# Both normalisations of the middle batches scaled by ScalarE, with a bias from GpSimd

**Profile.** How to read it: one execution, slowest core, us unless ns; L and a number is a source line. 1 busy time by engine, 2 the same in 40 slices (tenths; PEclk the granted TensorE clock), 3 DMA queues, 4 the chain that set the end, 5 groups by cost and what they waited for, 6 DMA issues and landing times.

```text
span 662.1 us, 13523 instructions
## 1 busy us (share of the span) xinstructions
PE 596.5 (90%) x4954; PEld 497.7 (75%) x4954; DVE 400.0 (60%) x952; ACT 375.7 (57%) x818; POOL 396.1 (60%) x613
## 2 busy tenths in 40 slices
PE   1778999999999999999878999999999999999992
PEld 1444556666656665666467899999999999999992
DVE  5679788888989887787364334334454444433220
ACT  3438787877777775765541554445555454555540
POOL 7303243424556455565456399998878888888223
PEclk9979999999999999998799799999999999999997
DMA  7627666633434232460012824444444434442113
GB/s 248 168 74 179 205 195 182 194 104 102 142 99 120 73 106 82 113 216 34 25 49 80 272 91 108 117 112 112 112 112 83 97 80 104 111 108 46 21 21 39
DMA packets 66419, 75.12 MB, mean 113 GB/s; under 512 B 5912, under 2 KB 61186, under 8 KB 66352
## 3 DMA queue, kind: packets, MB, share of 16 engines
q1 hardware_dynamic: 56048, 60.73, 31.0%
q0 software_dynamic: 9504, 13.00, 11.4%
q10 hardware_dynamic: 800, 0.52, 0.3%
HBM read 31.62 MB, written 22.48 MB: 82 GB/s over the span
## 4 chain that ended last, share of the span: by engine, by line
PE 65%; ACT 9%; issue 6%; DVE 6%; SPq 2%; DMA 1%; ACTq 1%; POOL 0%; another core or an unknown queue 0%; DVEq 0%; POOLq 0%
PE t_bank L1828 21%; PE bank L1843 14%; PE s_bank L1843 7%; PE bank L728 5%; PE t_bank L692 3%; PE t_bank L787 3%; ACT part L1065 2%; ACT pt L1006 2%; SPq L416 2%; PE t_bank L756 2%; PE s_bank L1813 1%; PE t_bank L771 1%; DVE mx L1225 1%; PE bank L740 1%; ACT pt L1004 1%
## 5 line engine op out<-in xcount | busy, mean ns | idle before, releaser
L1790 DVE TENSOR_TENSOR hl<-h,hh 128x384 fp32r<-128x384 f32 x128 | 100.7, 791 | 159.8 <-ACT h L1753 159.8
L579 POOL TENSOR_SCALAR_AFFINE_SELECT pt<-pt 128x256 f32<-128x256 f32 x192 | 82.8, 439 | 146.2 <-ACT pt L1006 114.0
L1750 ACT ACTIVATE hh<-t_bank 128x384 fp32r<-128x384 f32 x128 | 63.0, 492 | 134.7 <-PE t_bank L1828 132.4
L1225 DVE TENSOR_REDUCE mx<-s_bank 128x2 f32<-128x256 f32 (+2 forms) x192 | 122.3, 682 | 27.6 <-PE s_bank L672 26.9
L1703 POOL DMA_INDIRECT out<-yo,xr x48 | 74.8, 1559 | 57.4 <-ACT yo L1761 47.2
L1690 POOL TENSOR_TENSOR wl<-wr,wh 128x256 fp32r<-128x256 f32 x112 | 94.6, 881 | 1.2
L1006 ACT ACTIVATE pt<-t_bank 128x512 f32<-128x512 f32 x128 | 75.4, 604 | 29.7 <-PE t_bank L692 28.3
L1828 PE MATMUL t_bank<-xh,wh 128*128 128x384 f32 x256 | 87.3, 341 | 0.6 <-DVE xl L1784 0.6
L1828 PE MATMUL t_bank<-xl,wh 128*128 128x384 f32 x256 | 86.6, 338 | 0.0
L1828 PE MATMUL t_bank<-xh,wl 128*128 128x384 f32 x256 | 86.5, 338 | 0.0
L692 PE MATMUL t_bank<-qs,ks 98*128 98x384 bf16 (+2 forms) x384 | 75.5, 280 | 4.3 <-ACT pt L1006 2.7
(11 more groups left out here) (210 smaller groups left out, 1343.2 us busy)
## 6 DMA issues: line engine op xcount, KB each, us to landing
wr<-in_w SPq DMA_DIRECT2D x16, 1024.0 KB, 5.4
qs<-part SPq DMA_DIRECT2D x96, 96.0 KB
ks<-part SPq DMA_DIRECT2D x90, 96.0 KB
slot_rows<-empty SPq DMA_DIRECT2D x4, 1560.0 KB, 9.1
xr<-slot_rows SPq DMA_DIRECT2D x16, 390.0 KB, 3.3
wr<-in_x SPq DMA_DIRECT2D x8, 768.0 KB, 5.5
out<-hid SPq DMA_DIRECT2D x8, 384.0 KB
qs<-mT ACTq DMA_DIRECT2D x64, 3.0 KB
```

The lines of the kernel that those rows point to most:

```text
L579: pool.affine_select(out=blocks, in_=blocks, compare_op=ALU.is_ge, fill=0.0, base=0, pattern=[[0, 2], [1, P]], channel_multiplier=-1).then ...
L1225: ins = dve.tensor_reduce(mx[:, p // 2, j, 2 * (p % 2):2 * (p % 2) + 2], pair_region(s_bank, j), AX_X, ALU.max)
L1750: act.activation(hh[:, f, :], h_banks[f % NH], ACT.Gelu_apprx_tanh)
L1790: dve.tensor_tensor(hl[:, f, :], h[f % 2][:, :], hh[:, f, :].bitcast(F32), ALU.subtract).then_inc(hl_done, 1)
```

**Old kernel.**

| | before |
|---|---|
| median of 3 runs | 666.18 us (664.26 to 666.29) |
| the profiled execution | 663.87 us, its span 662.1 us |
| TensorE busy (matmul) | 596.5 us, 90% |
| VectorE busy | 400.0 us, 60% |
| ScalarE busy | 375.7 us, 57% |
| GpSimd busy | 396.1 us, 60% |
| granted TensorE clock, mean | 0.971 |

**Task.**

```python
def _layernorm(x, axis=-1, eps=1e-05):
    m = jnp.mean(x, axis=axis, keepdims=True)
    v = jnp.var(x, axis=axis, keepdims=True)
    return (x - m) / jnp.sqrt(v + eps)
...
    h = _L0_tok_ref(x, ...)                    # colour curve, clipped to 0..1
    h = jnp.concatenate([h, txt], axis=1)
    h = h + _L0_attn_ref(_layernorm(h, axis=-1), W_DKV, W_UK, W_UV, W_UQ, W_O)   # causal, 16 heads of 16
    h = h + _L0_ffn_ref(_layernorm(h, axis=-1), router_w, w1, w2, bias)          # top-2 of 8, capacity 768
```

**Change tried.** For the first norm of batches 2 to 7 and the second norm of batches 0 to 5, ScalarE computes x * rstd + (-mean * rstd) in place of VectorE's (x - mean) * rstd. GpSimd makes the negated mean and its product with the root right behind the root. ScalarE's three tiles stand one behind each of the three exponential units: of pair 2 in odd turns (second norm), of pair 3 in even turns (first norm). VectorE keeps the copy of the token numbers into the row tile, under a semaphore of its own, so that the waits on row_done count three a batch, not four. The norms of the first and last batches that lie outside stay on VectorE.

```diff
 def rstds(b):                                   # GpSimd
     ...
     pool.tensor_tensor(rstd[:, :], ve[:, :], neg_half[:, :], ALU.pow).then_inc(rstd_done, 1)
+    if b >= EARLY:
+        pool.tensor_scalar(fall[:, :], mv[:, :, 0], -1.0, None, ALU.mult).then_inc(lifted, 1)
+        pool.wait_ge(rstd_done, b + 1)
+        pool.wait_ge(lifted, 2 * (b - EARLY) + 1)
+        pool.tensor_tensor(lift[:, :], fall[:, :], rstd[:, :], ALU.mult).then_inc(lifted, 1)
 def rstds2(b):                                  # GpSimd
     ...
+    if b < B - 2:
+        pool.tensor_scalar(fall2[:, :], mv2[:, :, 0], -1.0, None, ALU.mult).then_inc(lifted2, 1)
+        pool.wait_ge(rstd2_done, b + 1)
+        pool.wait_ge(lifted2, 2 * b + 1)
+        pool.tensor_tensor(lift2[:, :], fall2[:, :], rstd2[:, :], ALU.mult).then_inc(lifted2, 1)
 # ScalarE
+        def scaled(b, t):
+            if t == 0:
+                act.wait_ge(lifted, 2 * (b - EARLY) + 2)
+                act.wait_ge(xnT_ps, KC * b)
+            act.activation(xn[:, t, :], hid[:, b, t, :], ACT.Identity, bias=lift[:, t:t + 1],
+                           scale=rstd[:, t:t + 1]).then_inc(xn_done, 1)
+        def scaled2(b, t):
+            q = b % NROW
+            if t == 0:
+                act.wait_ge(lifted2, 2 * b + 2)
+                if b >= NROW:
+                    act.wait_ge(sent[q], 16 * NT * TOPK * (b // NROW))
+            act.activation(row[q][:, t, 0:DIM], hid[:, b, t, :], ACT.Identity, bias=lift2[:, t:t + 1],
+                           scale=rstd2[:, t:t + 1]).then_inc(row_done, 1)
 ...
                 if cur:
                     exps(n, p, 0)
+                if odd and p == 2 and live(b - 1):
+                    scaled2(b - 1, 0)
+                if not odd and p == 3 and live(b + 2):
+                    scaled(b + 2, 0)
 ...                                             # the same behind exps(n, p, 1) and exps(n, p, 2), for tiles 1 and 2
 # VectorE
+        def tag(b):
+            ...
+            dve.tensor_copy(row[q][:, :, DIM:DIM + 1].bitcast(I32),
+                            token[:, NT * b:NT * b + NT].rearrange("p (t o) -> p t o", o=1)).then_inc(row_tag, 1)
                     if p == 2 and live(b - 1):
-                        scaled2(b - 1)
+                        tag(b - 1)
 ...
-                    if p == 3 and live(b + 2):
-                        scaled(b + 2)
```

More of the change, by code:

```diff
@@ L211, in front @@
     rstd = buf("rstd", [P, NT])
+    fall = buf("fall", [P, NT])
+    lift = buf("lift", [P, NT])
     ckvT = buf("ckvT", [P, T], F32R)
@@ L232, in front @@
     rstd2 = buf("rstd2", [P, NT])
+    fall2 = buf("fall2", [P, NT])
+    lift2 = buf("lift2", [P, NT])
     row = [buf(f"row{q}", [P, NT, ROW]) for q in range(NROW)]
@@ L334, in front @@
     row_done = sem("row_done")
+    row_tag = sem("row_tag")
+    lifted = sem("lifted")
+    lifted2 = sem("lifted2")
     rowT_ps = sem("rowT_ps")
@@ L556, in rstds2 @@
             pool.tensor_tensor(rstd2[:, :], ve2[:, :], neg_half[:, :], ALU.pow).then_inc(rstd2_done, 1)
+            if b < B - 2:
[3 more added lines that the diff above has]
+                pool.tensor_tensor(lift2[:, :], fall2[:, :], rstd2[:, :], ALU.mult).then_inc(lifted2, 1)
         def residual(b, t):
-            pool.wait_ge(row_done, (NT + 1) * b + NT + 1)
+            pool.wait_ge(row_done, NT * b + NT)
             pool.tensor_tensor(hid[:, b, t, :], hid[:, b, t, :], bias, ALU.add).then_inc(res_done, 1)
@@ L805, in rows_back @@
         def rows_back(b, c):
-            pe.wait_ge(row_done, (NT + 1) * b + NT)
+            pe.wait_ge(row_done, NT * b + NT)
             if b == B - 2:
@@ L1133, in scalar @@
                     exps(n, p, 1)
+                if odd and p == 2 and live(b - 1):
+                    scaled2(b - 1, 1)
+                if not odd and p == 3 and live(b + 2):
+                    scaled(b + 2, 1)
                 if p == 0 and cur:
@@ L1159, in scalar @@
                     exps(n, p, 2)
+                if odd and p == 2 and live(b - 1):
+                    scaled2(b - 1, 2)
+                if not odd and p == 3 and live(b + 2):
+                    scaled(b + 2, 2)
                 if odd and p == 0 and late(b + 2):
@@ L1332, in variances2 @@
             if b:
-                dve.wait_ge(row_done, (NT + 1) * b)
+                dve.wait_ge(row_done, NT * b)
             for t in range(NT):
                 dve.bn_aggr(mv2[:, t, :], stats2[:, t, :]).then_inc(var2_done, 1)
+        def tag(b):
+            q = b % NROW
+            if b >= NROW:
+                dve.wait_ge(sent[q], 16 * NT * TOPK * (b // NROW))
+            dve.tensor_copy(row[q][:, :, DIM:DIM + 1].bitcast(I32),
+                            token[:, NT * b:NT * b + NT].rearrange("p (t o) -> p t o", o=1)).then_inc(row_tag, 1)
         def scaled2(b):
@@ L1344, in scaled2 @@
                                   ALU.subtract, ALU.mult).then_inc(row_done, 1)
-            dve.tensor_copy(row[q][:, :, DIM:DIM + 1].bitcast(I32),
-                            token[:, NT * b:NT * b + NT].rearrange("p (t o) -> p t o", o=1)).then_inc(row_done, 1)
+            tag(b)
         def keep_logits(b):
@@ L1418, in late_bias @@
         def late_bias(b):
-            dve.wait_ge(row_done, (NT + 1) * b + NT + 1)
+            dve.wait_ge(row_done, NT * b + NT)
             dve.tensor_tensor(hid[:, b, :, :], hid[:, b, :, :],
```

**Outcome.** Run time went up by 6.4%.

| | before | after |
|---|---|---|
| median of 10 runs | 664.68 us | 707.0 us |
| ratio, after to before | | 1.0636 (95% interval 1.0601 to 1.067) |
| span of the profiled execution | 662.1 us | 704.1 us |
| granted TensorE clock, mean | 0.971 | 0.956 |
| ScalarE busy | 375.7 us | 393.5 us |

The account below looks back on a forecast made before the run. TensorE was taken as closest to the limit, busy 32.57 of 35 us. Odd turns about 16 us plus even turns 3, less VectorE's relief of about 4, gave +15 us: 681 us, range 670 to 692.

Parts of the forecast that it names:

- Where ScalarE would meet the scaling in the odd turns, and how long it would stand still: Odd turns, behind pair two's first exponential group: bias there at about 190.2, ScalarE stands still about 3.2 us.
- What the stall costs TensorE in an odd turn: TensorE, transposing the delayed context copy, waits nearly as long: 2 to 3.5 us per odd turn, about 16 in all.
- The even turns, put at 3 us: Even turns: roots come late too, but ScalarE's idle time hides most of it, 3 us in all.
- The relief of VectorE, put at 4 us: VectorE, rid of three scalings per norm, gives back about 4 us where TensorE waited for its maxima and residual.
- The size of one scaling, put at 0.45 us: Each scaling moved to ScalarE was taken to last about 0.45 us.
- The way to the other side: VectorE's lead makes the bias ready for ScalarE; relief of 1.3 us a turn shows, about 660 us; faster 0.07.

**Why the prediction had the direction right and the size wrong.**

**The main cause.** ScalarE stands still for a bias that GpSimd makes too late, ahead of a copy that TensorE's very next instruction needs. With the roots and the bias made two clips and an indirect store earlier in GpSimd's list, in the odd turns alone, and nothing else changed, the kernel took 680.7 us instead of 707.0, 17.2 us instead of 42.3 above the kernel before that ran beside it; with the two waits left in and all scalings put back on VectorE it took 702.2, against 664.2 for the kernel before. So the wait in the odd turns, with what it does to the clock behind it, is about 25 of the 42 us, and most of the rest is in the even turns.

**Where ScalarE would meet the scaling in the odd turns, and how long it would stand still: right.** I read from the end of the exponential group and the start of the root that it would stand still about 3.2 us a turn. It did so for 19.1 us in six turns, 3.2 us each. In the turn that I had read it was 3.84 us, mostly because GpSimd's negation of the mean took 0.70 us and not 0.2. That ScalarE takes nothing out of turn is what the page "PSUM — Partial Sum Buffer" of the Trainium skill, section "Engine vs sequencer instructions", states of its queue; the trace agrees, with the part copy, the row of maxima and the second exponential group, which all began only behind the late scaling.

**What the stall costs TensorE in an odd turn: the term that was too small.** The prediction followed the stall to the copy of the context, which TensorE transposes 1 us later, and took 2 to 3.5 us a turn, 16 us in all. The six odd turns lost 30.8 us, 5.1 each. So this is the step that failed: the stall was followed to a late reader, and two things were left out.
- The first instruction behind the scaling was not the second exponential group but the copy of a query or key part. It stands in the trace of the kernel before at 186.91 us, and TensorE's subtraction of that part at 187.45, right ahead of the value products; that subtraction is what comes next in TensorE's list. TensorE stood still 3.5 to 4.6 us in five of the six turns, longer than ScalarE, as the scaling (0.60 us) and the copy (0.47 us) come on top.
- Behind a stand of 4.58 us the granted clock was 0.50, and the 24 value products took 2.79 us, not 1.50. The prediction had no term for the clock. With 120 unread products put into that gap the clock stayed at 1.00, the block took 1.50 us, and the half turn behind the wait lost 1.8 us over six batches instead of 10.9. By the time of the whole kernel the halved clock is worth less, about 4 us (that kernel took 700.3 us, 5.8% above the kernel before, where the change took 6.4%, with intervals that overlap): in it the clock fell in some even turns instead. The page "TensorE: Matmul & The Clock Gate" of the Trainium skill, section "What's actually happening", states that how much of its clock the array is given depends on how busy it has been recently; the changed kernel and the one with the unread products agree.

**The even turns, put at 3 us, for ScalarE's idle time was to hide them: wrong.** This step failed too. With the first norm back on VectorE the kernel took 693.7 us in one run, 29.6 us above the kernel before instead of 42.3, so they cost about 13 us. ScalarE waited 8.3 us for that bias, and its first scaling stands ahead of a part copy there too, for which TensorE waited 1.3 to 2.1 us in five even turns, where it had waited for nothing of the kind. The waits alone, without scalings, lengthened the six half turns around that place by 8.1 us, the waits with the scalings by 15.6: here the work costs about as much as the wait. ScalarE's share of idle time was real, 7.7 of 35 us, but it lay elsewhere in the turn, mostly where ScalarE waited for TensorE.

**The relief of VectorE, put at 4 us: no run shows it.** VectorE's waits for TensorE's scores rose from 19.4 us (100 to 330 us of the kernel before) to 59.6 us (100 to 350 us of the changed one): TensorE was what came late there, and a VectorE with less to do only waits longer for it. With no wait for the bias worth the name (1.4 us), VectorE relieved of all 36 scalings and ScalarE doing them three in a row, the kernel still took 681.2 us; one step of its odd turns, from the first to the third pair of heads, came 2.8 us shorter over six batches, which may be relief or only time made up. There was no run in which the relief acted without the new work, so what it is worth by itself stays open; it was less than what the work cost in every arrangement tried.

**The size of one scaling, put at 0.45 us: 0.59 us.** That is 5 us over 36 scalings, on an engine where part of them are in the way.

**The way to the other side** was that VectorE's lead would bring the means, and so GpSimd's bias, early enough. In the odd turns it could not: in the one at 200 us the means were ready at 201.0 us, and GpSimd took them up at 205.04, because of its own list; VectorE could have been earlier still without any gain. In four of the six even turns the means did set the time: they were ready less than 0.1 us before GpSimd, which had waited for them, began.

**What to carry to other kernels.**

When an instruction that waits for something is put into the list of an in-order engine, look at the next two or three instructions behind it and at who needs them at once: here that reader stood still longer than the engine itself (4.58 against 3.84 us), though the engine was idle 7.7 of 35 us. Where TensorE is the one that will stand still, add what the clock may take from the block behind it, as read from a row of the same block at both levels (here 1.50 and 2.79 us). And before moving work between engines to fit a late input, see whether the input is late only because of its place in the list of the engine that makes it: here that was worth about 25 us.

**What the runs showed of the hardware that was not expected.**

- An ACTIVATE Identity of 128x256 from SBUF to SBUF, with bias and scale both read from a column, took 590 ns; of 128x512, 810 ns; a Relu of 128x512 with a bias column alone took 731 ns. The page "ScalarE: Activation LUTs" of the Trainium skill, section "What ACT_TABLE_LOAD costs", gives about 280 ns + 0.833 ns an element for an ACTIVATE whose bias is read from a column, and about 93 ns for each operand that is so read. By an estimate from these figures that is 707 ns for the Relu, and with the second column 800 ns and 586 ns for the two sizes of Identity: the traces agree to within 25 ns.
- The same negation of 128x3 on GpSimd took 0.23 us in an even turn of the changed kernel (at 187.20 us) and 0.70 us in an odd one (at 206.22 us). At 206.22 VectorE was running an operation with two inputs from SBUF:

```profile
205.40 1.40 DVE L1313 SCALAR_TENSOR_TENSOR g<-wr,prm,g 128x512 f32<-128x512 f32 x2
```

  In the three odd turns in which the negation began during such an operation it took 0.62 to 0.71 us, in the other three 0.23 to 0.24. The page "GPSIMD Engine Reference" of the Trainium skill, section "8. Key points", states that GpSimd shares its SBUF interfaces with VectorE and contends with VectorE's instructions that have two SBUF inputs; these rows agree with it, but no run tried it by itself.
- The place where the clock fell moved. When TensorE's gap in the odd turns was filled with 120 unread products, or taken away by making the roots earlier, the clock fell in even turns in which it had stayed up, behind stands of 1.8 to 2.1 us. In the kernel with the roots made earlier in the odd turns one such block of eight products took 3.58 us, most of it at a granted clock of 0.51, against 1.97 us at 1.00 for the same block in the changed kernel:

```profile
182.36 3.58 PE L773 MATMUL t_bank<-mat,cn 128*128 128x256 f32 x8 [2.11 <-ACT part L1082]
```

```profile
core 0: us, PE busy (x) PEld busy (x) DVE busy (x) ACT busy (x) POOL busy (x), PEclk, DMA share, GB/s
...
184.00:186.00 2.00, 2.00 (x6) 1.32 (x5) 0.02 (x1) 0.00 (x0) 0.00 (x0) 0.51 1.15 146
```

  Two equal stands of 2.1 us were followed by different clocks. With 48 unread products in the odd turns' gap, a stand of 2.11 us had a clock of 0.55 behind it and one of 2.64 us a clock of 1.00. So the last stand alone does not tell what the clock will be.
